# Filler matmuls of ones on TensorE ahead of the row-statistics and the first projections of a gated-scan and FFN layer

## The chip, the cores and the metric

One Trainium2 chip, all 8 NeuronCores. Cores 2b and 2b+1 work on batch b, one on each half of its 2048 tokens; there is no exchange between cores. The metric is the device time of the slowest core in microseconds (us). The kernel before takes 2346.79 us, the median of 3 runs (2346.65 to 2347.35).

## The reference, cut to what matters

```python
def attn(x):                                   # x: [4, 2048, 2048] f32
    xn = x * rsqrt(mean(x*x, -1) + 1e-5) * rms_w
    out_gate = silu(xn @ Wga.T) * (xn @ Wgb.T)
    f = sigmoid(xn @ Wf.T + Wf_b)
    z = (xn @ Wz.T) * sigmoid(xn @ Wzg.T)
    h = linear_scan(bf16(f), bf16(z))          # h_t = f_t * h_(t-1) + z_t over the tokens
    y = (bf16(out_gate) * h) @ Wout.T + Wout_b
    return y + x
x = layernorm(x + attn(x))
x = layernorm(x + ffn(x))    # (silu(x @ Wg.T) * (x @ Wu.T)) @ Wd.T, weights (q - 128) * scale, 2048 -> 8192 -> 2048
```

## The kernel before, in words

Each core holds 1024 of its own tokens. A core of the second half also needs the carry of the scan over the 1024 tokens before them, so every core first projects the tokens of the first half (`x_pre_fm`; zeros for a core of the first half) and then its own (`x_own_fm`). Tokens lie feature by feature: a block of 512 tokens is a tile of 128 partitions x 16 feature chunks x 512 tokens. Blocks are numbered n = 0, 1 (first half) and 2, 3 (own).

For a block, the mean of squares over 2048 features is made in three steps. ScalarE squares two feature chunks at a time (`squares(n, c)`, c = 0 to 7, L598) into one of four buffers `sq`. TensorE multiplies each by a 128x128 tile of ones and adds them up in bank 0 of `psB` (`stat(n, c)`, L401: two matmuls of 512 columns for each c). VectorE, with ScalarE for the root, makes 1/rms (`rms(n)`, L727 to L735, with ScalarE's L602 in between). Then VectorE writes the 16 normalised chunks (`xnorm(n, k)`, L741). The order of every engine's instructions is written out by hand, and semaphores tie them together.

TensorE's order at the start is: `stat(0, 0..7)`; `direct(0..3)`; `stat(1, 0..7)`; `direct(4..11)`; and then a long series of products of a seven-product scheme (L433), the output projection (L537) and the FFN (L567, L583). A `direct(g)` is one projection of 128 outputs for one block, 16 matmuls of 512 columns (L418). `direct(0)` and `direct(4)` are the first to read a block, and each of their 16 matmuls waits for its own `xnorm`. ScalarE's order at the start is: `squares(0, 0..7)`, `root(0)`, a wait for five small tables (`s_c`), `squares(1, 0..3)`, the evacuations of `direct(0)` and `direct(1)`, `squares(1, 4..7)`, that of `direct(3)`, `root(1)`. A square waits for the statistic four before it, because there are four buffers `sq`: `squares(1, 4)` waits for `stat(1, 0)`. VectorE waits for the five tables (`s_c` at 80, the last of them `idb`) before `rms(0)`. `psB` has two banks of 512 words. Bank 1 is first used by the transposes of L520, some 900 us into the kernel.

The tile `one` is written by GpSimd (L326), and `s_id` tells that it is.

Of the kernel before, what the change touches and what calls it, by code (L numbers as in the profile page):

```python
# [159 lines left out]
def build_program():  # L160
# [31 lines left out]
    def at(name, shape, dt, kb):  # L192
        return nc.alloc_sbuf_tensor_at(name, shape, dt, offset=base + int(kb * K))
# [35 lines left out]
    one = at("one", [128, 128], BF16, M + 1)  # L229
# [5 lines left out]
    psB = nc.alloc_psum_tensor("psB", [128, 2, 512], F32)  # L235
# [59 lines left out]
    with nc.Block() as block:  # L295
# [98 lines left out]
        def _(t):  # L394
            def stat(n, c):

                t.wait_ge(s_sq, 8 * n + c + 1)
                if c == 0 and n >= 1:
                    t.wait_ge(s_rv, 5 * (n - 1) + 1)
                for i in range(2):  # L400
                    ins = t.matmul(psB[:, 0, :], one[:], sq[(8 * n + c) % 4][:, i, :],  # L401
                                   start=(c == 0 and i == 0), stop=(c == 7 and i == 1))
                ins.then_inc(s_ss, 1)

            def direct(g):
                b, h, m = DIRECT[g]
                w = DIRECT_W.index((b, m))
                t.wait_ge(s_w[w % 4], 16 * (w // 4 + 1))
                if g >= NB:
                    if DIRECT[g - NB][2] == PZ:  # L410
                        t.wait_ge(s_vo, d_vo(g - NB))
                    else:
                        t.wait_ge(s_ao, d_ao(g - NB))
                for k in range(16):
                    if g in (0, 4):
                        t.wait_ge(s_xn, 16 * h + k + 1)
                    x = xq[0][(B11, B12)[h] if k < 8 else (B21, B22)[h]]
                    ins = t.matmul(psA[:, g % NB, :], wb[w % 4][:, k, :], x[:, k % 8, :], start=(k == 0), stop=(k == 15))  # L418
                ins.then_inc(s_mm, 1)

            t.wait_ge(s_id, 1)
            for c in range(8):
                stat(0, c)
            for g in range(4):
                direct(g)
            for c in range(8):
                stat(1, c)
            for g in range(4, ND):
                direct(g)

# [126 lines left out]
            for tc in range(2):  # L557
                tiles_in(4 * (tc + 1))
                off = tc * FFN_BLOCKS
                for ic in range(KI):  # L560
                    for s in range(2):
# [4 lines left out]
                        for k in range(16):  # L566
                            ins = t.matmul(psA[:, bank(g), :], wf[w % NF][:, k, :], xln[tc][k // 8][:, k % 8, :],  # L567
                                           start=(k == 0), stop=(k == 15))
# [528 lines left out]
```

## Time and profile before

| | us |
|---|---|
| median of 3 runs | 2346.79 |
| the profiled execution | 2363.05 |
| its span, slowest core (5) | 2361.5 |
| spans of its eight cores | 2339.2 to 2361.5 |
| busy TensorE (core 5) | 2284.5, 97% of the span |

The profile gives for each engine its busy time and, for a group of instructions, the idle time just before them and what ended it. A matmul's recorded duration includes its passage through the array, so matmuls in a row start closer together than they last. The granted clock of TensorE is given as a share of full speed: 1.00 is 2.4 GHz and 0.50 is 1.2 GHz. On cores other than 5 the records of the clock begin late, and 1.00 stands there for the first stretches whatever the clock was; the durations of the matmuls tell it.

### The profile page before, as it was taken

How to read it: one execution, taken by the hardware profiler on the slowest of the kernel's cores; microseconds unless marked ns; L12 is line 12 of the kernel's file. 1: busy time of each engine (PE TensorE's matmuls, PEld its weight loads, DVE VectorE, ACT ScalarE, POOL GpSimd, SP SyncE). 2: the span in 40 equal slices, each digit the busy share in tenths (PEclk: the TensorE clock that was granted, in tenths of full speed). 3: DMA queues.
4: the chain of work that ended last, by engine and by line, in shares of the span. 5: the costliest groups of instructions: out<-in, count | busy, mean ns of one | idle time of the engine just before them, and what ended most of it. 6: DMA issues, size and time to landing. Idle time of an engine off the chain costs nothing.

```text
span 2361.5 us, 29040 instructions; the slowest of 8 cores (2339.2 to 2361.5 us)
## 1 busy us (share of the span) xinstructions
PE 2284.5 (97%) x10456; PEld 1024.3 (43%) x10456; DVE 1104.6 (47%) x1649; ACT 368.8 (16%) x520; POOL 312.9 (13%) x533
## 2 busy tenths in 40 slices
PE   5899989999999998999999999999999999999996
PEld 1344434444444444444444444444444444444442
DVE  3657788666666665742323232333433232323333
ACT  3123322222222220011010100000130101000001
POOL 0000000011110110011111111111111111111110
PEclk7788999999999999999999999999999999999998
DMA  9346544566666643234444444444554444444443
GB/s 251 54 72 131 102 72 83 91 104 104 103 106 108 108 82 133 90 134 152 156 151 157 151 152 143 150 154 155 176 205 152 152 152 152 156 147 143 160 144 141
DMA packets 85241, 314.47 MB, mean 133 GB/s; under 512 B 10096, under 2 KB 10096, under 8 KB 83824
## 3 DMA queue, kind: packets, MB, share of 16 engines
q0 software_dynamic: 76032, 276.86, 44.2%
q1 hardware_dynamic: 9072, 35.77, 4.4%
q8 instruction: 88, 1.44, 0.2%
q14 instruction: 49, 0.40, 0.1%
HBM read 279.04 MB, written 8.39 MB: 122 GB/s over the span
## 4 chain that ended last, share of the span: by engine, by line
PE 92%; DVE 4%; issue 1%; DMA 1%; ACT 1%; SPq 0%; DVEq 0%; ACTq 0%
PE psA L567 37%; PE psA L433 29%; PE psA L583 19%; PE psA L537 4%; PE psA L418 3%; DVE hj L766 1%; DMA ut<-x_own 1%; DVE rin L729 1%; DMA idb<-ident_bf 1%; PE psB L401 0%; PE psB L520 0%; DVE xq L747 0%; DVE z_sb L798 0%; DVE tB L826 0%; DVE wc L760 0%
## 5 line engine op out<-in xcount | busy, mean ns | idle before, releaser
L433 PE MATMUL psA<-xq,wc 128*128 128x512 bf16 x2440 | 560.9, 386 | 10.7 <-ACT tB L646 9.8
L433 PEld LDWEIGHTS psA<-xq,wc 128*128 128x128 bf16 x2440 | 241.4, 99 | 310.3 <-issue 53.8
L950 DVE TENSOR_SCALAR wb<-wb 128x2048 bf16<-128x2048 bf16 x256 | 178.0, 698 | 392.3 <-DMA wb<-wgu 202.5
L583 PE MATMUL psA<-wb,hh 128*128 128x512 bf16 x1344 | 293.7, 379 | 2.6 <-DVE hh L988 2.6
L710 ACT ACTIVATE gas<-psA,gscv 128x512 f32<-128x512 f32 x128 | 88.1, 688 | 964.4 <-PE psA L567 964.4
L433 PE MATMUL psA<-xq,wb 128*128 128x512 bf16 x976 | 235.8, 386 | 0.0
L988 DVE SCALAR_TENSOR_TENSOR hh<-psA,uscv,gas 128x512 bf16<-128x512 f32 x128 | 96.0, 750 | 280.6 <-PE psA L567 267.5
L583 PEld LDWEIGHTS psA<-wb,hh 128*128 128x128 bf16 x1344 | 131.3, 98 | 161.6 <-issue 3.5
L950 DVE TENSOR_SCALAR wf<-wf 128x2048 bf16<-128x2048 bf16 x128 | 89.0, 699 | 207.5 <-DMA wf<-wgu 107.0
L380 POOL DMA_DIRECT2D wb<-wgu x172 | 109.7, 639 | 459.6 <-PE psA L567 443.6
L567 PE MATMUL psA<-xln_b,wb 128*128 128x512 bf16 x688 | 162.5, 379 | 0.0
L567 PE MATMUL psA<-xln_c,wb 128*128 128x512 bf16 x688 | 162.5, 379 | 0.0
L567 PE MATMUL psA<-xln_a,wb 128*128 128x512 bf16 x688 | 162.5, 379 | 0.0
L567 PE MATMUL psA<-xln_d,wb 128*128 128x512 bf16 x688 | 162.5, 379 | 0.0
L583 PE MATMUL psA<-wf,hh 128*128 128x512 bf16 x704 | 155.5, 379 | 0.0
L433 PEld LDWEIGHTS psA<-xq,wb 128*128 128x128 bf16 x976 | 96.7, 99 | 119.2 <-issue 17.2
L760 DVE TENSOR_TENSOR wc<-wb,wb 128x1024 bf16<-128x1024 bf16 x183 | 119.7, 682 | 0.0
L583 PEld LDWEIGHTS psA<-wf,hh 128*128 128x128 bf16 x704 | 68.9, 98 | 83.0
L380 POOL DMA_DIRECT2D wf<-wgu x84 | 55.6, 662 | 371.0 <-PE psA L567 218.8
L537 PE MATMUL psA<-wo_a,hg 128*128 128x512 bf16 x448 | 102.4, 381 | 0.4 <-DVE ut L962 0.4
L567 PEld LDWEIGHTS psA<-xln_c,wb 128*128 128x128 bf16 x688 | 67.3, 98 | 81.1
L567 PEld LDWEIGHTS psA<-xln_a,wb 128*128 128x128 bf16 x688 | 67.3, 98 | 81.2
(92 smaller groups left out, 1871.8 us busy)
## 6 DMA issues: line engine op xcount, KB each, us to landing
wb<-wgu POOLq DMA_DIRECT2D x172, 512.0 KB, 3.5
wf<-wgu POOLq DMA_DIRECT2D x84, 512.0 KB, 3.5
wb<-wdn POOLq DMA_DIRECT2D x84, 512.0 KB, 3.7
wf<-wdn POOLq DMA_DIRECT2D x44, 512.0 KB, 3.6
wb<-wf POOLq DMA_DIRECT2D x32, 512.0 KB, 8.1
wb<-wzg POOLq DMA_DIRECT2D x32, 512.0 KB, 7.6
wb<-wz POOLq DMA_DIRECT2D x32, 512.0 KB, 7.8
xs<-x_pre_fm SPq DMA_DIRECT2D x16, 512.0 KB, 14.2
```

Source lines behind the costliest of these rows:

```text
L380: g.dma_start(out=wf[w % NF][:], in_=src).then_inc(s_wf[w % NF], 16)
L418: ins = t.matmul(psA[:, g % NB, :], wb[w % 4][:, k, :], x[:, k % 8, :], start=(k == 0), stop=(k == 15))
L433: ins = t.matmul(psA[:, bank, :], w(k), x[:, k, :], start=(first and k == 0), stop=(k == 7), skip_group_check=True)
L537: ins = t.matmul(psA[:, bank(g), :], hg[:, k, tt * 128:(tt + 1) * 128], wo_k(k)[:, dc * 512:(dc + 1) * 512], start=(k == 0), stop=(k == KS ...
L567: ins = t.matmul(psA[:, bank(g), :], wf[w % NF][:, k, :], xln[tc][k // 8][:, k % 8, :], start=(k == 0), stop=(k == 15))
L583: ins = t.matmul(psA[:, bank(g), :], hh[:, k, j * 128:(j + 1) * 128], wd[w % NF][:, (i % 4) * 512:(i % 4 + 1) * 512], start=(k == 0), stop ...
L710: a.activation(gas[ic % 3][:], psA[:, BANK[g % NB], :], AF.Silu, scale=gscv[:, ic:ic + 1]).then_inc(s_ao, 1)
L729: v.reciprocal(rin[:], rin[:]).then_inc(s_rv, 1)
L760: v.tensor_tensor(wc[q % 2][i][:], l, r, op).then_inc(s_cb, 1)
L766: v.tensor_tensor_scan(hj[:], f_sb[ks % 2][:], z_sb[ks % 2][:], 0.0, ALU.mult, ALU.add).then_inc(s_sc, 1)
L950: v.tensor_scalar(wf[w % NF][:], wf[w % NF][:], -128.0, None, ALU.add).then_inc(s_of, 1)
L988: v.scalar_tensor_tensor(hh[:, ic, :], psA[:, BANK[g % NB], :], uscv[:, ic:ic + 1], gas[ic % 3][:], ALU.mult, ALU.mult).then_inc(s_vo, 1)
```

## The change

A helper `filler(n)` issues n matmuls of 128 columns, with the tile of ones as both operands, into bank 1 of `psB`, where nothing reads them. TensorE issues 16 of them ahead of each of the 16 statistics of blocks 0 and 1, and 80 between the last statistic of a block and its first projection. These are 2 x (8 x 16 + 80) = 416 matmuls, each with a weight load. No other engine's instructions change, and no wait is added.

```diff
@@ -418,13 +418,22 @@
+            def filler(n):
+
+                for _ in range(n):
+                    t.matmul(psB[:, 1, 0:128], one[:], one[:], start=True, stop=True)
+
             t.wait_ge(s_id, 1)
             for c in range(8):
+                filler(16)
                 stat(0, c)
+            filler(80)
             for g in range(4):
                 direct(g)
             for c in range(8):
+                filler(16)
                 stat(1, c)
+            filler(80)
             for g in range(4, ND):
                 direct(g)
```

On TensorE, after the last matmuls of `direct(3)`, the kernel before goes on with the statistics of block 1 (`sq` is the tile of squares) and then with `direct(4)`:

```order
L418 MATMUL psA<-xq_1_44,wb_79 128x512 x8
L401 MATMUL psB<-sq_59,one 128x512 x2
L401 MATMUL psB<-sq_60,one 128x512 x2
L401 MATMUL psB<-sq_61,one 128x512 x2
L401 MATMUL psB<-sq_62,one 128x512 x2
L401 MATMUL psB<-sq_59,one 128x512 x2
```

The changed kernel has at the same place:

```order
L418 MATMUL psA<-xq_1_44,wb_79 128x512 x8
L424 MATMUL psB<-one 128x128 x16
L401 MATMUL psB<-sq_59,one 128x512 x2
L424 MATMUL psB<-one 128x128 x16
L401 MATMUL psB<-sq_60,one 128x512 x2
L424 MATMUL psB<-one 128x128 x16
L401 MATMUL psB<-sq_61,one 128x512 x2
```

Every pair of a statistic now stands behind 16 fillers, the pair that another engine is waiting for too.

## Rows read from the trace of the kernel before

**Rows 1.** The page: busy time, slices of the span, chain that ended last.

```profile
PE 2284.5 (97%) x10456; PEld 1024.3 (43%) x10456; DVE 1104.6 (47%) x1649; ACT 368.8 (16%) x520; POOL 312.9 (13%) x533
PE   5899989999999998999999999999999999999996
PE 92%; DVE 4%; issue 1%; DMA 1%; ACT 1%; SPq 0%; DVEq 0%; ACTq 0%
```

**Rows 2.** Spans of the cores and their mean granted clock.

```profile
core 2: 2343.7 us, clock 0.988
...
core 5: 2361.5 us, clock 0.972
...
core 7: 2345.2 us, clock 0.985
```

**Rows 3.** Timeline of TensorE, core 7: start, length, line, count, idle before.

```profile
7.40 1.01 PE L401 MATMUL psB<-sq,one 128*128 128x512 bf16 x2 [7.40 <-ACT sq L598]
...
19.50 1.01 PE L401 MATMUL psB<-sq,one 128*128 128x512 bf16 x2 [0.69 <-ACT sq L598]
29.40 21.35 PE L418 MATMUL psA<-xq,wb 128*128 128x512 bf16 x64 [8.88 <-DVE xq L741]
50.59 2.48 PE L401 MATMUL psB<-sq,one 128*128 128x512 bf16 x10
...
55.32 0.59 PE L401 MATMUL psB<-sq,one 128*128 128x512 bf16 x2 [0.35 <-ACT sq L598]
65.58 35.84 PE L418 MATMUL psA<-xq,wb 128*128 128x512 bf16 x128 [9.68 <-DVE xq L741]
...
113.08 1.89 PE L433 MATMUL psA<-xq,wb 128*128 128x512 bf16 x8
114.81 1.89 PE L433 MATMUL psA<-xq,wc 128*128 128x512 bf16 x8
```

**Rows 4.** Timeline of ScalarE, core 7: the four last squares of block 1.

```profile
51.28 3.90 ACT L598 ACTIVATE sq<-xs 128x1024 bf16<-128x1024 f32 x4 [6.74 <-PE psB L401]
```

**Rows 5.** Timeline of VectorE: its first instruction, on core 0, then on core 7.

```profile
20.41 0.69 DVE L727 TENSOR_SCALAR var<-psB 128x512 f32<-128x512 f32 x1 [20.41 <-PE psB L401]
...
21.12 0.69 DVE L727 TENSOR_SCALAR var<-psB 128x512 f32<-128x512 f32 x1 [21.12 <-DMA idb<-ident_bf]
```

**Rows 6.** Matmuls of 128 columns (transposes), core 5: by line, then two timeline rows.

```profile
L520 PEld LDWEIGHTS psB<-idb,xln_tm x128: 97/98/152, 917.1 to 1026.0; 128*128 128x128 bf16 x128
L520 PE MATMUL psB<-idb,xln_tm x128: 219/219/314, 917.2 to 1026.1; 128*128 128x128 bf16 x128
...
917.16 1.86 PE L520 MATMUL psB<-idb,xln_tm 128*128 128x128 bf16 x16 [8.32 <-DVE xln_tm L972]
...
933.57 1.06 PE L520 MATMUL psB<-idb,xln_tm 128*128 128x128 bf16 x16
```

**Rows 7.** Windows of core 5 around 917 us: busy by engine, PEclk, DMA, GB/s.

```profile
917.00:919.00 2.00, 1.84 (x17) 1.84 (x18) 1.90 (x4) 0.00 (x0) 0.00 (x0) 0.50 0.38 74
...
920.00:921.00 1.00, 1.00 (x4) 0.40 (x3) 0.00 (x0) 0.15 (x1) 0.00 (x0) 0.65 1.03 434
921.00:923.00 2.00, 2.00 (x12) 0.88 (x10) 0.98 (x1) 0.00 (x0) 0.00 (x0) 1.00 0.08 33
```

**Rows 8.** Windows of core 7 (first four) and of core 2 (the last).

```profile
57.00:58.00 1.00, 0.00 (x0) 0.00 (x0) 0.00 (x0) 1.00 (x1) 0.00 (x0) 0.91 0.02 8
58.00:59.00 1.00, 0.00 (x0) 0.00 (x0) 0.19 (x1) 0.70 (x2) 0.00 (x0) 0.50 0.00 0
...
65.60:75.60 10.00, 8.85 (x16) 1.61 (x16) 9.90 (x16) 0.00 (x0) 0.00 (x0) 0.50 0.00 1
...
78.00:79.00 1.00, 1.00 (x5) 0.44 (x4) 1.00 (x2) 0.17 (x1) 0.00 (x0) 0.85 0.58 78
...
60.00:61.00 1.00, 0.00 (x0) 0.00 (x0) 1.00 (x1) 0.00 (x0) 0.00 (x0) 0.64 0.00 0
```

**Rows 9.** Timeline of TensorE, core 5, then windows of core 5.

```profile
52.62 3.63 PE L401 MATMUL psB<-sq,one 128*128 128x512 bf16 x12
...
57.46 0.69 PE L401 MATMUL psB<-sq,one 128*128 128x512 bf16 x2 [0.26 <-ACT sq L598]
...
121.05 2.27 PE L433 MATMUL psA<-xq,wb 128*128 128x512 bf16 x8
123.14 2.27 PE L433 MATMUL psA<-xq,wc 128*128 128x512 bf16 x8
...
43.00:44.00 1.00, 1.00 (x5) 0.34 (x3) 0.00 (x0) 0.00 (x0) 0.00 (x0) 0.76 0.99 365
...
90.00:100.00 10.00, 10.00 (x40) 4.14 (x39) 2.54 (x4) 1.28 (x2) 0.53 (x1) 0.81 0.58 103
```

## The prediction

> **What bounds the kernel now.** I read the page first: TensorE is busy for 97% of the span and makes 92% of the chain that ended last; only its first slice of the span is half empty [rows 1]. What the change can win or lose lies in that slice, and a microsecond won or lost there should come out at the end, since TensorE is nearly full behind it. Next the spans of the cores. Core 5 is the slowest of the profiled execution with 2361.5 us, core 7 has 2345.2 [rows 2]. The profiled execution took 2363.05 us, 1.55 more than its span. The median of the runs, 2346.79, is 16.3 below it, and just where core 7 would put it (2345.2 + 1.55 = 2346.75). So I work the sum out on core 7, and come back to core 5.
>
> The timeline of core 7 shows the beginning [rows 3]. TensorE is idle until 7.40 us, then does eight pairs of matmuls for the statistics of block 0, one each time that a square is ready. The last pair starts at 19.50 and ends at 20.51. After 8.88 us of waiting for the first normalised chunk it does 64 matmuls (29.40 to 50.75), the statistics of block 1 (50.59 to 55.91), waits 9.68 us, and goes on at 65.58 with hardly a gap. The two waits of some 9 us are VectorE's and ScalarE's work on 1/rms, which no filler shortens. What the fillers can win is the clock after those waits; what they can cost is room ahead of the statistics.
>
> **What a filler costs.** A matmul of 128 columns with its own 128x128 weight load stands in the trace as the transposes [rows 6]. Sixteen of them at full clock take 1.06 us, one alone lasts 219 ns, so they start (1.06 - 0.22) / 15 = 0.056 us apart. Sixteen behind an idle time of 8.32 us take 1.86 us, the slow ones lasting 314 ns: (1.86 - 0.31) / 15 = 0.103 us apart, at half clock [rows 6, 7]. A matmul of 512 columns starts (114.81 - 113.08) / 8 = 0.216 us after the one before it [rows 3]; at half clock a pair takes 1.01 us where it takes 0.59 at full clock [rows 3], so 0.21 more, 0.43, for each.
>
> **Fillers in the statistics of block 1.** Here TensorE does not wait for the first tokens; it comes late. It arrives at 50.59 with the first squares long made, and the rest follow every 3.90 / 4 = 0.97 us [rows 4]. With the fillers each statistic takes 16 x 0.056 + 2 x 0.216 = 1.33 us, more than the 0.97 of a square, so nothing of it hides: eight take 10.6 us, and the last matmul's passage adds 0.38 - 0.22 = 0.16, together 10.8. Before it was 55.91 - 50.59 = 5.3 us [rows 3]. That is +5.5 us, on the path: rms(1), the 16 chunks and `direct(4)` all stand behind the last pair. The clock is full here (pairs of 0.59 us).
>
> **Fillers in the statistics of block 0.** The 16 before the first pair run from about 1.3 us to 3 us and are free. Squares come every (19.50 - 7.40) / 7 = 1.73 us. At half clock a statistic with fillers takes 16 x 0.103 + 2 x 0.43 = 2.5 us and TensorE falls behind by 0.8 each; at full clock it takes 1.33 and gains 0.4 each. After the idle time at 917 us the clock was at full speed 3.5 to 4 us after TensorE began (0.65 between 920 and 921, 1.00 from 921) [rows 7]; here that is after one or two statistics, so it falls behind by about 1 to 1.5 us and has caught up before the eighth. Then the last pair takes 0.59 in place of 1.01: -0.4. On core 0 VectorE waits for that pair, but on core 7 its first instruction waits for the small table `idb` until 21.12, 0.6 us after the pair [rows 5], and there the gain is nothing. I take -0.2; the ends are -0.4 and, where the clock rises late, +1.0.
>
> **The 80 fillers.** At full clock they take 4.5 us, at half clock 8.2, both under the waits of 8.88 and 9.68 us [rows 3]: no cost, hidden by VectorE's and ScalarE's work on 1/rms. If that cover were gone they would cost 4.5 us each.
>
> **What the clock gives back.** It comes only if the clock is still full when the projections run without waiting. On core 7 the 16 matmuls that wait for their chunks take 10 us in any case, since a chunk takes VectorE 0.67 us [rows 8]; at 75.6 the rest runs at half clock until about 78.3 [rows 8], 2.7 us, which costs 1.35. In the first stage: 15 x 0.664 + 48 x 0.216 + 0.38 = 20.7 us would do for the 64 matmuls, and they took 21.35: 0.65. On core 5 the clock rises at about 43.5 [rows 9], 4 us after its matmuls stop waiting at 39.4, which costs 2.0. So at most 0.65 + 1.35 = 2.0 us on core 7, and about 4 on the worst core.
>
> I count nothing of it. The 80 fillers end 4.5 us into a wait of 9, so TensorE is idle again for 8.88 - 4.5 = 4.4 us (less 0.2 or so) and 9.68 - 4.5 = 5.2 us. After the statistics of block 1 the clock fell at about 57.9 on core 7, 2 us after the last matmul, and on core 2 within 60 to 61, 3.3 us after its last at 57.0 [rows 8]. Both are shorter than 4.4. And then come 10 us in which a matmul at full clock would fill 0.216 of every 0.67 us, a third.
>
> **Sum.** +5.5 - 0.2 + 0 + 0 = +5.3 us on a core at full clock. On core 5, at a clock of 0.81 [rows 9], a 512-column matmul goes every (123.14 - 121.05) / 8 = 0.261 us and a filler, by the same ratio, about every 0.068: 8 x (1.09 + 0.52) + 0.17 = 13.1 us against 58.15 - 52.62 = 5.5: +7.6. Against its own time the profiled execution would become 2363.05 + 7.4 = 2370.4 if its slowest core stood at 0.81 again, 2346.75 + 5.3 = 2352.1 for core 7. The median stands where core 7 does, so I forecast 2352.1 us. A measurement of this kernel can tell 0.2%, 4.7 us, from no change, and the forecast is just beyond it.
>
> **Rivals.**
>
> The clock stays full (not slower by more than 0.2%). If 4 to 5 us of idling does not bring the clock down, or the slow stretch keeps it up, core 7 wins 2.0 us back: +3.3, 2350.1 us. With one of the two stages it is +4.0 to +4.7. The rows on the falling clock speak against it; that TensorE was busier just before the wait than it is now speaks for it. 18%.
>
> The fillers run slower than transposes. They all write the same 128 columns of one bank, and each loads its weights anew. If a filler had to wait for its weight load, 98 ns [rows 6], a statistic would take 2.0 us, eight 16.0, and the sum would be +10.7: 2357.5 us. Against it: the transposes load weights in 98 ns too and start 56 ns apart. 7%. The Trainium skill, on the page "TensorE: Matmul & The Clock Gate", section "Back-to-back issue gap", gives about 81 ns for a load and matmul of 128 columns in a sustained stream, and the sum by it would be an estimated +8.7 us. By that rule, the trace does not agree: 16 in a row went at 56 ns.
>
> The statistics of block 0 fall behind. If the clock stays at half there, the eighth pair ends at 7.40 + 8 x 2.5 + 0.2 = 27.6 us instead of 20.5, and VectorE, who waited until 21.12, starts 6.5 us later: +12, 2358.8 us. A clock that rises two or three statistics late gives +1 to +2 on top of the forecast. 8% together.
>
> Faster. Core 5 loses 16.3 us to core 7 [rows 2], and it stood at 0.81 in its early stages [rows 9]. If the moved work of the start kept the slowest core of the timed runs out of 0.81, they would gain up to 16.3 - 5.3 = 11 us, against 2363. It decides only where that core stands at 0.81, and the median says that it does not: 4%, at about 2342 us. The same mechanism the other way, one more core at 0.81, gives 2363 to 2370 us: 4%. The Trainium skill says on the same page, section "What's actually happening", that operands of all ones do not trip the limiter which brings the 13/16 clock; 0.81 in the rows is that level, and fillers of ones would then bring it to no core, while the same page ties it to dense work on three cores of a die.
>
> **How the numbers follow.** The forecast has 59%, with its own range of 2350.5 to 2354. It lies only 0.6 us above the mark of 4.7, and where the clock rises after a wait differs by 1 to 2 us between cores, so a fifth of it, 12%, falls within 0.2%. With the 18% of the kept clock and 3% of small leftovers that makes within 0.2%: 0.33. Faster: 0.04. Slower: 0.63. The range of 2348 to 2358.5 us leaves out the full stall of block 0 and the cases of 0.81.
>
> **What would show it right or wrong.** In the profile of the changed kernel, on a core at full clock: the statistics of block 1 last 10.8 us with no wait for ScalarE inside; fillers start 0.056 us apart; the last pair of block 0 ends within 0.5 us of where it did; two idle times of 4 to 5 us stand before `direct(0)` and `direct(4)`; and the granted clock is 0.50 through the 16 waiting matmuls. The prediction is wrong if the clock is 1.00 there (it then costs some 2 us less), if a square is what the statistics wait for, or if later stages take back what the start loses.

## The result, and the profile after

The changed kernel is slower by a quarter of a per cent. The ratio of its runs to those of the kernel before is 1.0027, with a 95% interval of 1.0015 to 1.0038, or +3.5 to +8.9 us of 2347; the forecast of 2352.1 us is a ratio of 1.0023. The plain medians of twelve runs each are 2357.67 and 2349.31 us, but they count runs in which two or all four cores of a die stood at a lower clock; these are left out of this ratio and of every range of runs below, though the later ratios still count a few in which that clock lay only some 1% lower. The eight runs of the changed kernel that are left took 2351.64 to 2360.12 us, their median 2353.2.

The profiled execution took 2356.75 us; its slowest core is core 0 with 2355.2 us, and core 7 took 2351.0. This is TensorE's timeline on core 7 (start, length, line, count, idle time before), to be laid beside [rows 3]:

```profile
1.41 1.86 PE L424 MATMUL psB<-one 128*128 128x128 bf16 x16 [1.41 <-POOL one L326]
8.90 1.01 PE L401 MATMUL psB<-sq,one 128*128 128x512 bf16 x2 [5.62 <-ACT sq L607]
9.70 1.91 PE L424 MATMUL psB<-one 128*128 128x128 bf16 x16
...
19.34 1.06 PE L424 MATMUL psB<-one 128*128 128x128 bf16 x16
20.45 0.59 PE L401 MATMUL psB<-sq,one 128*128 128x512 bf16 x2
20.88 4.63 PE L424 MATMUL psB<-one 128*128 128x128 bf16 x80
29.43 0.38 PE L418 MATMUL psA<-xq,wb 128*128 128x512 bf16 x1 [3.92 <-DVE xq L750]
...
52.17 1.06 PE L424 MATMUL psB<-one 128*128 128x128 bf16 x16
53.06 0.59 PE L401 MATMUL psB<-sq,one 128*128 128x512 bf16 x2
...
62.34 0.59 PE L401 MATMUL psB<-sq,one 128*128 128x512 bf16 x2
62.77 4.63 PE L424 MATMUL psB<-one 128*128 128x128 bf16 x80
72.60 35.62 PE L418 MATMUL psA<-xq,wb 128*128 128x512 bf16 x128 [5.21 <-DVE xq L750]
```

Sixteen fillers take 1.86 us at half clock and 1.06 at full clock, to the hundredth what the sixteen transposes took [rows 6]. The statistics of block 1 run from 52.17 to 62.93, 10.76 us, where they took 5.3 [rows 3], and there is no idle time left in them. ScalarE now waits for TensorE at each of the last four squares of block 1, where it ran through before [rows 4]. Two of them:

```profile
53.75 1.06 ACT L607 ACTIVATE sq<-xs 128x1024 bf16<-128x1024 f32 x1 [7.63 <-PE psB L401]
55.08 1.06 ACT L607 ACTIVATE sq<-xs 128x1024 bf16<-128x1024 f32 x1 [0.27 <-PE psB L401]
```

The windows of core 7 (engines' busy time, then the granted clock, DMA share, GB/s) show what became of the clock in the second wait:

```profile
68.00:70.00 2.00, 0.00 (x0) 0.00 (x0) 1.88 (x2) 0.00 (x0) 0.00 (x0) 1.00 0.00 0
70.00:72.00 2.00, 0.00 (x0) 0.00 (x0) 1.68 (x3) 0.00 (x0) 0.00 (x0) 0.80 0.00 0
72.00:74.00 2.00, 1.24 (x3) 0.31 (x3) 2.00 (x4) 0.00 (x0) 0.00 (x0) 0.50 0.02 4
74.00:84.00 10.00, 8.99 (x17) 1.90 (x18) 9.90 (x16) 0.79 (x1) 0.33 (x1) 0.50 0.00 0
84.00:85.00 1.00, 1.00 (x4) 0.33 (x3) 1.00 (x3) 0.99 (x2) 0.20 (x1) 0.57 0.00 0
85.00:86.00 1.00, 1.00 (x6) 0.45 (x5) 1.00 (x2) 0.19 (x1) 0.00 (x0) 1.00 0.79 61
```

The fillers end at 67.4, and the clock falls at about 71.2, before the first chunk comes. It stays at 0.50 while the matmuls wait for their chunks and rises again at about 84.9, some two microseconds after they stop waiting. So the second projections ran as they did before.

Core by core, the start of the product series (the first L433 before, L442 after) can be taken apart into five pieces. Read from the same timeline on every core, in us, as means over cores that stood at full clock, core 0 of the changed kernel left out:

| | first chunk's matmul | `direct(0..3)` | statistics 1 | wait | `direct(4..11)` | products begin |
|---|---|---|---|---|---|---|
| before (cores 0 to 3, 6, 7) | 29.3 | 21.8 | 5.32 | 9.67 | 36.0 | 102.1 |
| after (cores 1 to 7) | 29.4 | 22.0 | 10.76 | 9.68 | 35.8 | 107.6 |
| difference | +0.1 | +0.2 | +5.44 | 0 | -0.2 | +5.5 |

(Where the record of a stage's first matmul is missing, its start is put one chunk, 0.66 us, earlier.) Core 0 is another matter. Its first vector instruction came 6.5 us late, and its chain of waits, in order of time (start, length, what), says what it waited for:

```profile
8.63 18.72 DMA idb<-ident_bf
27.52 0.70 DVE var L736
28.31 0.64 ACT rin L611
29.04 3.36 DVE rin L738
```

It is the transfer of the last small table, `idb`, 32 KB, issued at 8.63 and landed 18.7 us later; on the other cores it took 12 to 13 us, and on core 7 of the kernel before VectorE's first instruction stood at 21.12 [rows 5]. VectorE waits for all five tables, though it needs `idb` for nothing.

### The profile page after: what moved, and what is told of

It is laid out like the page before. It is cut to its first block, busy times and chain, and to the rows that moved or that the text cites. A ratio compares the mean times of both kernels' runs of the same rounds, so it can differ in the third digit from the quotient of the medians.

```text
span 2355.2 us, 29872 instructions; the slowest of 8 cores (2345.7 to 2355.2 us)
## 1 busy us (share of the span) xinstructions
PE 2286.0 (97%) x10872; PEld 1045.4 (44%) x10872; DVE 1106.4 (47%) x1649; ACT 368.9 (16%) x520; POOL 313.1 (13%) x533
## 4 chain that ended last, share of the span: by engine, by line
PE 91%; DVE 5%; issue 1%; DMA 1%; ACT 1%; SPq 0%; DVEq 0%; ACTq 0%
PE psA L576 38%; PE psA L442 28%; PE psA L592 19%; PE psA L546 4%; PE psA L418 2%; DVE hj L775 1%; DMA idb<-ident_bf 1%; DMA ut<-x_own 0%; PE psB L401 0%; DVE rin L738 0%; PE psB L529 0%; DVE xq L756 0%; PE psB L424 0%; DVE wc L769 0%; DVE z_sb L807 0%
## 5 line engine op out<-in xcount | busy, mean ns | idle before, releaser
L442 PE MATMUL psA<-xq,wc 128*128 128x512 bf16 x2440 | 552.2, 381 | 14.9 <-ACT tB L655 12.6
L442 PEld LDWEIGHTS psA<-xq,wc 128*128 128x128 bf16 x2440 | 239.3, 98 | 307.6 <-issue 24.0
L442 PE MATMUL psA<-xq,wb 128*128 128x512 bf16 x976 | 230.8, 379 | 0.0
L442 PEld LDWEIGHTS psA<-xq,wb 128*128 128x128 bf16 x976 | 95.7, 98 | 115.7 <-issue 1.1
L576 PEld LDWEIGHTS psA<-xln_d,wb 128*128 128x128 bf16 x688 | 67.3, 98 | 81.2
L576 PEld LDWEIGHTS psA<-xln_b,wb 128*128 128x128 bf16 x688 | 67.3, 98 | 81.2
```

Of the source, the lines that this page charges most:

```text
L442: ins = t.matmul(psA[:, bank, :], w(k), x[:, k, :], start=(first and k == 0), stop=(k == 7), skip_group_check=True)
```

## The experiments

Below, the range of each kernel's runs is given, and its ratio to the kernel before in runs of the same chip; on the three chips used, the kernel before has a median of 2346.5 to 2346.7 us. Where the ratio is too coarse, the profile decides: "products begin" is read on every core, as in the table above.

**Is the price that of the statistics of block 1?** Two kernels, one without these fillers and one with nothing else.

```diff
# e1_no_stat1, against the changed kernel
             for c in range(8):
-                filler(16)
                 stat(1, c)
# e2_only_stat1, against the kernel before (with filler() defined)
             for c in range(8):
+                filler(16)
                 stat(1, c)
```

> The changed kernel without the 16 fillers ahead of each statistic of block 1; all others stay. Theory (the whole price lies there, every microsecond of it on the path): the statistics of block 1 last 5.3 us again instead of 10.76, and the time falls by 5.4 us against the changed kernel, to within 0.1% of the kernel before. Rival A (the fillers of block 0 or the 80 cost too, by their place or by the instruction loads they bring forward into the time of the first transfers): the time stays 2 us or more above before. Rival B (the ones that remain give clock back): up to 2 us below before.

> The kernel before with nothing but the 16 fillers ahead of each statistic of block 1. Theory: statistics of block 1 last 10.76 us, and the time is that of the changed kernel, +5.4 us or 1.0023 times before. Rival A: clearly less than the changed kernel, because the other fillers had a part in its cost. Rival B: +7 us, because the other fillers gave 1 to 2 us back.

Without them, eight runs took 2345.8 to 2349.6 us, ratio 0.9995 (0.9976 to 1.0015); the statistics last 5.32 us on all eight cores, and the products begin at 102.7 us on average (101.8 to 104.3). With them alone, four runs took 2352.7 to 2354.6 us, ratio 1.0024 (1.0010 to 1.0039); the statistics last 10.76 us and the products begin at 107.7 (106.5 to 108.6). The one gives the whole loss back, the other has the whole of it. As far as 1 us can be told here, the rivals fall: in these stages and on the mean, the other 288 fillers neither cost nor win. Whether they make single cores late is taken up at the end of the next section.

**Is it the count of fillers, or what exceeds the pace of the squares?** The second kernel with 4 fillers in place of 16.

```diff
-                filler(16)
+                filler(4)
                 stat(1, c)
```

> As the run with fillers ahead of the statistics of block 1 alone, but with 4 in place of 16: 4 x 0.056 + 0.43 = 0.66 us for a statistic, less than the 0.97 us that ScalarE needs for a square. Theory (only what exceeds the squares' pace costs): the statistics last 5.3 + 0.2 = 5.5 us, since only the fillers ahead of the first delay the square that waits for it. Rival (fillers cost by their count): 8 x 0.22 = 1.8 us more, 7.1 us.

One execution took 2345.39 us. TensorE's timeline on core 0:

```profile
51.08 0.39 PE L424 MATMUL psB<-one 128*128 128x128 bf16 x4
51.30 0.59 PE L401 MATMUL psB<-sq,one 128*128 128x512 bf16 x2
...
55.66 0.39 PE L424 MATMUL psB<-one 128*128 128x128 bf16 x4
56.04 0.59 PE L401 MATMUL psB<-sq,one 128*128 128x512 bf16 x2
66.30 3.89 PE L418 MATMUL psA<-xq,wb 128*128 128x512 bf16 x6 [9.67 <-DVE xq L747]
```

From 51.08 to 56.63 it is 5.55 us, and 5.54 or 5.55 on every core: 0.22 more than without fillers, the four ahead of the first statistic. The 28 behind them are free. So a filler costs where the pair behind it is awaited and the other engine's pace leaves no room for it. The timed run is a single one and adds nothing to this; the stage in the profile shows it.

**Why did the clock give nothing back? Fill the waits.** The kernel without fillers in the statistics of block 1, with enough of them to last through both waits.

```diff
-            filler(80)
+            filler(145)
             for g in range(4):
...
-            filler(80)
+            filler(165)
             for g in range(4, ND):
```

> As the run without fillers in the statistics of block 1, but with 145 and 165 fillers in place of 80 and 80, enough to fill the two waits of 8.3 and 9.7 us at full clock. Theory (80 end 4.5 us too soon and the clock falls): the granted clock is 1.00 when the 16 waiting matmuls begin. Whether it then stays through 10 us in which TensorE is busy for a third is open: if it does, direct(0..3) take 20.7 us instead of 21.2 to 22.7, and direct(4..11) 34.4 instead of 35.7 to 36.4, and the time is 2 to 3 us below before; if it falls again during those 10 us, the two stages last as before and the time is the same as before (what the waiting time costs is then the thin stretch, not the idle one).

Six runs took 2346.1 to 2351.2 us, ratio 1.0007 (0.9977 to 1.0036). The windows of core 2 and then its timeline:

```profile
60.00:65.00 5.00, 5.00 (x94) 5.00 (x91) 4.67 (x4) 0.00 (x0) 0.00 (x0) 1.00 0.01 3
...
68.00:69.00 1.00, 0.57 (x2) 0.19 (x2) 1.00 (x2) 0.00 (x0) 0.00 (x0) 1.00 0.00 0
69.00:70.00 1.00, 0.71 (x2) 0.10 (x1) 1.00 (x3) 0.00 (x0) 0.00 (x0) 0.64 0.00 0
70.00:72.00 2.00, 1.77 (x4) 0.31 (x3) 2.00 (x4) 0.00 (x0) 0.00 (x0) 0.50 0.00 0
...
56.32 9.37 PE L424 MATMUL psB<-one 128*128 128x128 bf16 x165
66.16 0.38 PE L418 MATMUL psA<-xq,wb 128*128 128x512 bf16 x1 [0.46 <-DVE xq L749]
66.82 0.38 PE L418 MATMUL psA<-xq,wb 128*128 128x512 bf16 x1 [0.29 <-DVE xq L749]
```

The clock is full when the first chunks come and falls at 69.3, 3.1 us into the stretch in which a matmul runs and then waits for its chunk. `direct(4..11)` last 35.7 to 36.4 us on the eight cores, as before. The idle time that the fillers left was one of two things that stood in the way; the thin stretch behind it is the other. On two cores VectorE's first instruction came at 32.24 and 28.15 us, again for `idb`, and these began the products at 112.4 and 108.3 against 102.2 to 104.1 for the other six.

**Fill the thin stretches too.**

```diff
                 for k in range(16):
                     ...
                     ins = t.matmul(psA[:, g % NB, :], ...)
+                    if g in (0, 4) and k < 15:
+                        filler(6)
```

> As the run that fills both waits (145 and 165 fillers, none in the statistics of block 1), with 6 more fillers behind each of the first 15 waiting matmuls of direct(0) and direct(4): 0.216 + 6 x 0.056 = 0.55 us of the 0.664 us between two chunks, on a TensorE that waits for VectorE there. Theory (it was the thin stretch that brought the clock down): the granted clock stays 1.00 from the statistics of block 0 to the series of products; direct(0..3) take 20.7 us and direct(4..11) 10.0 + 112 x 0.216 + 0.2 = 34.4 us on every core, against 21.2 to 23 and 35.0 to 36.6, and the products begin 2 to 3 us earlier than in the kernel before, the time falls by the same, 0.1%. Rival A: the fillers hold the matmuls up (the chunks' pace rises above 0.664 us). Rival B: the clock falls all the same, and nothing changes.

TensorE's timeline on core 7:

```profile
66.14 0.38 PE L418 MATMUL psA<-xq,wb 128*128 128x512 bf16 x1 [0.46 <-DVE xq L751]
66.35 0.50 PE L426 MATMUL psB<-one 128*128 128x128 bf16 x6
66.80 0.38 PE L418 MATMUL psA<-xq,wb 128*128 128x512 bf16 x1
...
76.08 24.55 PE L418 MATMUL psA<-xq,wb 128*128 128x512 bf16 x113
```

The chunks' pace stays 0.66 us, and the 113 last matmuls take (24.55 - 0.38) / 112 = 0.216 us each from the first on. `direct(0..3)` last 20.5 to 20.7 us and `direct(4..11)` 34.3 or 34.4 on every core, as expected, and the products begin at 99.4 us on average, 2.7 earlier than in the kernel before. But of nine runs eight took 2343.5 to 2347.6 us and one 2353.1, in which cores 1 and 7 ended some 9 us behind the others; the median is 2345.3 and the ratio 0.9991 (0.9971 to 1.0011): a microsecond or so, not 2.7. Where did the rest go? The next rows of core 7, and then the same of core 1:

```profile
103.92 3.62 PE L443 MATMUL psA<-xq,wc 128*128 128x512 bf16 x16
109.71 2.46 PE L443 MATMUL psA<-xq,wc 128*128 128x512 bf16 x8 [2.18 <-DVE wc L770]
111.96 1.91 PE L401 MATMUL psB<-sq,one 128*128 128x512 bf16 x4
113.66 2.21 PE L443 MATMUL psA<-xq,wb 128*128 128x512 bf16 x8
...
108.55 1.89 PE L443 MATMUL psA<-xq,wc 128*128 128x512 bf16 x8 [2.18 <-DVE wc L770]
110.28 1.03 PE L401 MATMUL psB<-sq,one 128*128 128x512 bf16 x4
111.14 1.89 PE L443 MATMUL psA<-xq,wb 128*128 128x512 bf16 x8
```

Behind a wait of 2.18 us for VectorE, core 7 falls to half clock (its windows have 0.94 for 110 to 111 and 0.50 for 111 to 114): from the product to the statistics it needs 2.25 us and for these 1.70, where core 1 needs 1.73 and 0.86. Cores 0, 3 and 7 lost 1.6 to 1.7 us there in all (the expectation of the last run says 1.4 to 3.1, which was read too roughly), five cores nothing; and core 7 was the slowest of this execution (2343.6 us). The same wait of 2.18 us stands in every kernel here but the last, which fills it, and cores 0 and 5 of the changed kernel show the same loss behind it. Over all the profiles it came on 6 of 14 cores where the stretches before were filled (this kernel and the same with the tables moved, below, without its two cores at 0.81), and on 3 of 78 at full clock in the others. So the paced kernel loses there a part of what it wins; why it does so oftener is not shown.

**Tables out of the way, by another queue.** The late table needs a cure of its own. First its issue was moved: on the kernel before, on the run just shown, and on the changed kernel.

```diff
         def _(g):
             g.memset(one[:], 1.0).then_inc(s_id, 1)
+            for dst, src in ((rmv, d_rms), (fbv, d_fb), (gscv, d_gsc), (uscv, d_usc), (idb, d_idb)):
+                g.dma_start(out=dst[:], in_=src).then_inc(s_c, 16)
```

(and the same loop taken from the sync engine's list).

> The kernel before, no filler in it, with the five small tables issued by GpSimd's queue right after the tile of ones instead of on the sync engine's queue between the 8 transfers of block 0 and the 8 of block 1. Theory (VectorE's first instruction waits for the last table, which lands late at times: 22.4 us on one core of the kernel before, 27.5 on one of the changed kernel, 28.2 and 32.2 on two of the run that fills the waits; the slowest core of a run is the one where it does): its first instruction follows the last statistic on every core, at 20 to 21.5 us, the cores end within some 4 us of one another, and the median falls by 1 to 4 us with a narrower spread of runs. Rival: the tables now take their share from the first tokens' transfers and the first squares come 1 us later on all cores; nothing is won.

> Both together: the two waits and the thin stretches filled, none in the statistics of block 1, and the tables on GpSimd's queue. Theory: 2 to 3 us from the clock and the late table gone: 2342 to 2345 us, 0.1 to 0.2% below before. Rival: the gains are under the spread between runs.

> The changed kernel as it was, with the tables on GpSimd's queue. It asks whether the late table is what makes some undisturbed runs of the changed kernel 2357 to 2360 us while most are 2352 to 2353. Theory: VectorE's first instruction follows the last statistic on every core, and the undisturbed runs lie together at 2351 to 2353 us, +5 us over before. Rival: runs of 2357 us and more remain, with another wait late.

The late table is gone: VectorE's first instruction waits for TensorE on all 24 cores. But the last of the first tokens come later. In the kernel before with the tables moved, the last statistic of block 0 ends at 22.1 to 23.4 us instead of 19.9 to 21.1, and its runs took 2347.4 to 2348.7 us, ratio 0.9998 (0.9973 to 1.0023). The paced kernel took 2344.9 to 2348.0, ratio 0.9998 (0.9976 to 1.0020), the changed one 2353.6 to 2356.2, ratio 1.0028 (1.0011 to 1.0045): the runs of 2357 us and more are gone and the lowest too. The rival of the first of these held, with 2 us where it said 1.

**Tables out of the way, by the semaphore.** Nothing moves in a queue; the two tables needed at the start keep `s_c`, the other three get a semaphore that is waited for where they are read.

```diff
-                        sy.dma_start(out=dst[:], in_=src).then_inc(s_c, 16)
+                        sy.dma_start(out=dst[:], in_=src).then_inc(s_c if dst in (rmv, fbv) else s_c2, 16)
...
-            v.wait_ge(s_c, 80)
+            v.wait_ge(s_c, 32)
```

> The kernel before, no filler in it, with the semaphore of the five small tables split in two: VectorE and ScalarE wait at the start for the two that they need there (rms weights and bias), and the other three (the last is the late one) are waited for where they are read, hundreds of microseconds on. Nothing is moved in any queue, unlike in the run with the tables on GpSimd's queue, where the last statistic ended 2 us later. Theory (only the last table is late, not the two first): VectorE's first instruction waits for TensorE on every core and comes 0.1 us after the last pair of block 0; undisturbed runs fall by 0 to 1 us. Rival: the first two land late too, and nothing changes.

> The changed kernel with the same split of the semaphore. Theory: its undisturbed runs of 2357 to 2360 us were those in which a core waited for the last table; with the split all of them lie at 2351 to 2354 us, +5.4 us over before. Rival: the spread stays, so something else is late in those runs.

On the kernel before, VectorE's first instruction now waits for TensorE on all eight cores, so the two first tables are not the late ones; in the time it changes nothing that can be measured: 2345.3 to 2347.2 us, ratio 0.9997 (0.9987 to 1.0007). On the changed kernel eight runs took 2351.1 to 2354.5 us, where it had 2351.6 to 2360.1 without the split. Its ratio, 1.0011 (0.9983 to 1.0040), is too coarse to use; the products begin at 107.6 us on average, 106.5 to 108.5, with no core out of line.

**All of it together.** The paced kernel, the split, and fillers in the wait of 2.18 us.

```diff
             bank_free(q, "G", 4 + q % 2)
+                if q == 0:
+                    filler(34)
                 t.wait_ge(s_cb, 5 * q + 3)
```

> The run that fills the two waits and the thin stretches (no fillers in the statistics of block 1), with the split of the semaphore and with 34 more fillers (1.9 us) in the wait of 2.2 us that stands ahead of the fifth product of the first step, the one for VectorE's wc at 105 to 110 us. In the profile of the run without these, three cores of eight had their clock fall in that wait and lost 1.4 to 3.1 us there, more or less what they had won (the product behind it took 2.5 us instead of 1.9, the statistics 1.9 instead of 1.0). Theory: the second pair of statistics of block 2 comes 12.95 us after the first on every core, no core falls back, and undisturbed runs lie at 2343 to 2345 us, 2 to 3 us (0.1%) below before. Rival: the clock falls later instead, at the next wait, and the time stays within 1 us of the run without it.

TensorE's timeline on core 0, which had fallen there:

```profile
106.07 2.06 PE L427 MATMUL psB<-one 128*128 128x128 bf16 x34
108.62 1.67 PE L444 MATMUL psA<-xq,wc 128*128 128x512 bf16 x7 [0.49 <-DVE wc L774]
110.13 1.03 PE L402 MATMUL psB<-sq,one 128*128 128x512 bf16 x4
```

On all eight cores the second pair of statistics of block 2 comes 12.95 us after the first, and the products begin at 99.1 us, 3 earlier than before. Eight runs took 2342.8 to 2347.5 us, their median 2344.3, ratio 0.9991 (0.9981 to 1.0001). That is the lowest median of all the kernels here, 2.2 us below the kernel before and 1 below the paced kernel without these two edits. The interval just reaches 1: the profile shows a gain stage by stage, and the timed runs do not establish it.

## Why the prediction was right, and where a step was missed

Point by point, by its steps.

- What a filler costs: 0.056 and 0.103 us, read off sixteen transposes. The sixteen fillers took 1.06 and 1.86 us. Right, and with it the two rivals fell, that they wait for their weight loads and that they run at the 81 ns of the Trainium skill ("TensorE: Matmul & The Clock Gate", section "Back-to-back issue gap"). (The sum by the 81 ns leaves out the -0.2 of block 0; with it the estimate is +8.5, not +8.7.)
- Statistics of block 1: +5.5 us forecast, +5.44 measured, alone the cause by the runs with and without it.
- Statistics of block 0: -0.2 forecast, with TensorE catching up in time. On core 7 it had: the pairs take 0.59 us from the third on, and the last one waits for nothing but its square. The last pair ended at 21.04 us, 0.53 later than before, but its first square came 1.5 later too. The gain of 0.2 is not seen: the first matmul of the projections came 0.1 us later on average, within the ends of -0.4 and +1.0.
- The 80 fillers: free. Right: they took 4.63 us and on core 7 ended 3.9 and 5.2 us before the first chunk.
- The clock gives nothing back: forecast 0, measured +0.2 and -0.2 in the two stages. The reason given, that 4 to 5 us of idling bring the clock down, held (it fell 3.8 us after the last filler on core 7). The prediction named the thin stretch behind as a second reason without a price; the run that fills the waits shows it to be enough by itself in the second stage.
- The sum: +5.3, against +5.5 in the profile and a ratio whose interval is +3.5 to +8.9 us.
- What was missed: the late table. The prediction used the wait for `idb` only as a cover of 0.6 us that made a gain vanish [rows 5]. That this table can come 6 to 11 us late, and that the slowest core of eight is then the one where it does, was in no case. The step that missed is the term of block 0, -0.2 with ends of -0.4 and +1.0: it took the table's landing as fixed at 21.12 us, and on core 0 of the profiled execution VectorE started at 27.52. In each of the three runs of 2357 to 2360 us a single core ended 4 to 7 us behind the next one. In the profiled one it was the late table; for the other two there is no trace, but with the table's wait split off no such run came in eight. Two of the three lie outside the range, which did not reckon with them; five of the eight runs are free of it and carry the ratio.
- The rival "the clock stays full" was priced at 2.0 us in all, 0.65 and 1.35, on core 7; with both stages kept at full clock the runs gave 2.7 on average. Its condition did not hold, and even filling the waits to their end did not bring it about.
- The rival "Faster" does not add up. A core taken out of 0.81 would end where core 7 does, at 2346.75 + 5.3 = 2352 us; the 11 us are a gain on 2363, and 2342 us follows from nothing in the rows. The runs are slower, so its 4% was not called on.
- The sentence on operands of ones and the 13/16 clock stands in the Trainium skill on the page that it names ("TensorE: Matmul & The Clock Gate"), but under "Seeing it yourself". No run here tests it, for the fillers always stand among matmuls of data. Core 5 of the kernel before stood at 0.81 in its profiled execution [rows 9] and core 4 with it, no core of the changed kernel did, and cores 2 and 3 of the paced kernel with the tables moved did, from about 52 to 210 us (2362.9 us in all).

What stays partly open is whether the fillers of block 0 have a part in the late table. In the profiles it was seen on 3 of 32 cores of the four kernels that have these fillers and wait for `idb`, and on none of 24 in three that have none. The timed runs lean the same way. Six of 31 runs of those four kernels ended 3.5 us or more above their kernel's median, and one of 69 of those three, a run of the kernel before of 2355.2 us in which one core ended 9 us behind the next at full clock. Of the 47 runs in which the table was moved or no longer waited for, 33 of them with these fillers, none did. (The mark of 3.5 is set where the runs leave a gap, and narrowly: the next lower ones lie 3.3 to 3.4 above their medians.) So such a run seems to need both, the wait for all five tables and, nearly always, the fillers of block 0. With these fillers TensorE's instructions are loaded earlier: on the cores looked at, the queue of instruction loads moves its first block at 10 to 30 us, where it does so at 40 us or later without them, while the DMA engines are full. That would fit, but the fillers of block 0 were not taken out alone, and no run shows the load to be the cause.

## What to carry to other kernels

A dummy matmul is free only in front of something that is not awaited: ahead of each awaited instruction, add up its time and compare it with the pace of the engine that feeds it, and leave it out where TensorE arrives late anyway. To hold the clock here, all of the low stretch had to be filled, the slow-fed matmuls behind the wait too, and the next wait as well; filling the waits alone won nothing. And on eight cores look at the core that ends last: one semaphore that lumps a table needed later with those needed now makes single runs end some 3.5 to 7 us higher, as much as the 5.4 of the change under study (one of them by the trace, the others by what the split did to them).

## What the runs showed of the hardware

- The clock falls without a long idle time. With the wait filled to 0.5 us, it fell 3.1 us into a stretch where TensorE ran one matmul of 0.216 us in every 0.66 (core 2). With six fillers of 0.056 us in each, it stayed at 2.4 GHz through both stages on all cores (34.3 or 34.4 us for `direct(4..11)`).
- Behind a wait of 2.18 us the clock fell on three cores of eight in the paced kernel and not on five, and this cost 1.6 to 1.7 us.
- The transfer of `idb`, 32 KB, issued between 8 transfers of 512 KB and 8 more, took 10.7 to 13.9 us on 53 cores and 18.7, 19.6 and 24.0 on three. With the five small tables on GpSimd's queue instead, the last pair of block 0 came some 2 us later.
